# Attention: the values of a key tile weighed in one go of 512 columns behind every second step

### What does this kernel compute?

```python
def _L2_attn_ref(x, Wq, Wk, Wv):
    H, hd = 16, D // 16
    q, k, v = ...                      # (N, H, S, hd)
    energy = jnp.einsum('nhqd,nhkd->nhqk', q, k)
    attn = jax.nn.softmax(energy / jnp.sqrt(jnp.float32(hd)), axis=3)
    out = jnp.einsum('nhql,nhld->nhqd', attn, v)
    return out.transpose(0, 2, 1, 3).reshape(N, S, D)
```

### What does the change do?

One `weigh` per key tile multiplies all 512 query columns; it stands behind steps 2, 4 and 6, and for the last key tile behind step 0 of the next unit. Semaphore counts are halved to match. The turn of the next maxima moves from step 2 to step 3.

```diff
-            sp.wait_ge(S["at_pv"], 2 * NT * NU)
+            sp.wait_ge(S["at_pv"], NT * NU)
...
-            def weigh(u, kt, half):
+            def weigh(u, kt):
 
                 b, g = u // NG, u % NG
-                q0 = half * (L // 2)
-                if kt == 0 and half == 0 and u:
+                if kt == 0 and u:
                     pe.wait_ge(S["at_os"], u)
                 pe.wait_ge(S["at_p"], 16 * u + 4 * kt + 4)
                 for j in range(4):
                     c = (kt * NH + 4 * g + j) * VW
-                    mm = pe.matmul(bank[6][32 * j:32 * j + 32, q0:q0 + L // 2], VA[b][:, c:c + 32],
-                                   PT[kt % 2][j][:, q0:q0 + L // 2], start=(kt == 0 and half == 0),
-                                   stop=(kt == NT - 1 and half == 1))
+                    mm = pe.matmul(bank[6][32 * j:32 * j + 32, :], VA[b][:, c:c + 32], PT[kt % 2][j],
+                                   start=(kt == 0), stop=(kt == NT - 1))
                 mm.then_inc(S["at_pv"], 1)
...
-                        if i >= 2:
-                            weigh(u, i // 2 - 1, i % 2)
-                        elif u:
-                            weigh(u - 1, 3, i)
-                        if i == 2 and u + 1 < NU:
+                        if i % 2 == 0 and i:
+                            weigh(u, i // 2 - 1)
+                        elif i == 0 and u:
+                            weigh(u - 1, 3)
+                        if i == 3 and u + 1 < NU:
                             turn_max(u + 1)
...
-                for half in range(2):
-                    weigh(NU - 1, 3, half)
+                weigh(NU - 1, 3)
...
             def take_out(u):
-                act.wait_ge(S["at_pv"], 2 * NT * (u + 1))
+                act.wait_ge(S["at_pv"], NT * (u + 1))
...
                         if n >= 8 and i % 4 == 0:
-                            act.wait_ge(S["at_pv"], 2 * (n // 4 - 1))
+                            act.wait_ge(S["at_pv"], n // 4 - 1)
```

### Where does the old version spend its time?

How to read it: one execution, slowest core, us unless ns; L and a number is a source line. 1 busy time by engine, 2 the same in 40 slices (tenths; PEclk the granted TensorE clock), 3 DMA queues, 4 the chain that set the end, 5 groups by cost and what they waited for, 6 DMA issues and landing times.

```text
span 806.4 us, 9675 instructions
## 1 busy us (share of the span) xinstructions
PE 678.7 (84%) x3642; PEld 346.6 (43%) x3642; DVE 465.5 (58%) x806; ACT 330.8 (41%) x567; POOL 179.8 (22%) x287
## 2 busy tenths in 40 slices
PE   6996697528589999797989999988998989898856
PEld 3554363305212232222222565655565546555523
DVE  3228956791798897898752465546244533453432
ACT  3346329604338878575675422222222212222211
POOL 5300410301711111010110745113111221131220
PEclk9999789759759999898895999999999999999977
DMA  8100000140624200000000000000000000000000
GB/s 334 52 0 2 5 1 0 23 56 1 79 44 80 44 2 3 2 2 2 2 3 1 13 1 1 1 0 1 0 1 1 0 14 1 0 1 2 13 13 14
DMA packets 10087, 16.39 MB, mean 20 GB/s; under 512 B 2920, under 2 KB 7720, under 8 KB 9528
## 3 DMA queue, kind: packets, MB, share of 16 engines
q1 hardware_dynamic: 8888, 14.18, 7.1%
q0 software_dynamic: 1152, 1.58, 1.6%
HBM read 8.02 MB, written 1.05 MB: 11 GB/s over the span
## 4 chain that ended last, share of the span: by engine, by line
PE 69%; DVE 17%; POOL 4%; ACT 4%; issue 3%; DMA 2%; SPq 0%; ACTq 0%; DVEq 0%
PE two L583 14%; PE bank L594 11%; PE bank L507 8%; PE bank L583 7%; DVE tiles L1094 6%; PE bank L495 6%; DVE mx L1295 5%; PE two L466 3%; PE bank L338 2%; POOL rstd L876 2%; PE bank L350 2%; PE bank L654 2%; PE bank L344 2%; ACT tiles L787 1%; PE two L350 1%
## 5 line engine op out<-in xcount | busy, mean ns | idle before, releaser
L787 ACT ACTIVATE tiles<-bank 128x512 f32<-128x512 f32 x256 | 141.3, 596 | 73.2 <-PE bank L495 72.1
L1295 DVE TENSOR_REDUCE mx<-two 128x2 f32<-128x1024 f32 x128 | 151.8, 1217 | 23.4 <-PE two L466 22.8
L583 PE MATMUL two<-xF,gu 128*128 128x512 f32 x256 | 119.1, 609 | 0.0
L876 POOL TENSOR_TENSOR tiles<-QS,tiles 128x512 f32<-128x512 f32 x32 | 44.8, 1401 | 217.5 <-DVE QS L1094 217.3
L507 PE MATMUL bank<-tiles,VA 128*32 128x256 f32 x1024 | 88.5, 421 | 0.0
L803 ACT ACTIVATE KS<-two 128x512 f32<-128x512 f32 x64 | 38.2, 597 | 119.5 <-PE two L583 119.5
L1094 DVE TENSOR_TENSOR tiles<-tiles 128x512 f32<-128x512 f32 (+2 forms) x108 | 69.1, 684 | 25.0 <-ACT tiles L742 12.9
L1094 DVE TENSOR_TENSOR QS<-KS,two 128x512 f32<-128x512 f32 x48 | 32.5, 683 | 75.6 <-ACT KS L803 75.6
L876 POOL TENSOR_TENSOR rstd<-var,kc 128x4 f32<-128x4 f32 x28 | 35.9, 1297 | 175.0 <-DVE var L1098 174.9
L583 PEld LDWEIGHTS two<-xF,gu 128*128 128x128 f32 x256 | 48.6, 196 | 55.8 <-issue 55.6
L594 PEld LDWEIGHTS bank<-dn,QS 128*128 128x128 f32 (+1 forms) x512 | 65.8, 191 | 15.6 <-issue 15.4
(11 more groups left out here) (340 smaller groups left out, 948.0 us busy)
## 6 DMA issues: line engine op xcount, KB each, us to landing
tiles<-tiles SPq DMA_DIRECT2D x48, 64.0 KB
gu<-in_gu SPq DMA_DIRECT2D x2, 1376.0 KB, 14.1
dn<-in_dn SPq DMA_DIRECT2D x1, 1536.0 KB, 16.1
QS<-tiles SPq DMA_DIRECT2D x24, 64.0 KB
KS<-tiles POOLq DMA_DIRECT2D x24, 64.0 KB, 4.2
wb<-in_wb SPq DMA_DIRECT2D x1, 1344.0 KB, 9.8
xF<-in_xf SPq DMA_DIRECT2D x4, 256.0 KB, 4.0
out<-tiles SPq DMA_DIRECT2D x4, 256.0 KB, 2.0
```

The source lines that it names most:

```text
L583: mm = pe.matmul(bank[2 * (n % 3) + s][0:cn, :], gu[:, s, e, c0:c0 + cn], x_(b), start=True, stop=True)
L787: act.activation(PT[(i // 4) % 2][i % 4], bank[4 + i % 2][:, :], ACT.Exp, scale=float(HD) ** -0.5).then_inc(S["at_p"], 1)
L876: return pool.tensor_tensor(out, a, b_, op)
L1295: dve.reduce_max(dst, two[i % 2][:, :, :], AX.X).then_inc(S["at_max"], 1)
```

### What were the times without the change?

| what | value |
|---|---|
| median of 3 runs | 806.83 us |
| profiled execution: own time, span | 808.24 us, 806.4 us |
| TensorE busy | 678.7 us, 84% |
| VectorE busy | 465.5 us, 58% |
| ScalarE busy | 330.8 us, 41% |
| mean granted TensorE clock | 0.902 of full |
| weighing (L507), busy | 88.5 us in 1024 instructions |
| granted clock, 240 to 320 us | 1.00 |
| VectorE busy, 340 to 360 us | 19.04 of 20 us |

### Faster or slower?

New time over old: 1.011, so slower.

The changed kernel takes 817.71 us (median of 8 runs, 814.14 to 823.05), the kernel before 809.14 us (8 runs, 806.69 to 812.53): a ratio of 1.011, with a 95% interval of 1.0074 to 1.0146. It is slower by 1.1%. The prediction was 815.5 us in a range of 805 to 826, with slower by over 1% as the likeliest of the three.

A forecast was written before the change was run, and what follows sets the result against it. No engine is full; the exchange of TensorE and ScalarE through two PSUM banks sets the pace. A quiet unit loses 0.66 us; about 13 units' worth adds 8.7 us, giving 815.5 us, 805 to 826 in 8 of 10 cases.

The forecast's parts named there:

- slower by over 1%: Whole kernel: this outcome got a chance of 0.49, against 0.36 for within 1% and 0.15 for faster by over 1%.
- The pair of steps: Exponentials in attention: ScalarE runs dry about 0.7 us a pair, which takes 2.86 us, 0.41 more; 1.64 for a unit's four.
- The block's length: Weighing on TensorE: doubled, it takes about 0.98 to 1.1 us; halved instructions save at most 0.15 us a pair.
- What is given back: Attention unit: the take-out's 0.46 us wait goes, turns of maxima and output hide where TensorE waits; a quiet unit takes 12.04.
- The count of units: Attention, 16 units: VectorE holds some and hides their loss; about 13 units' worth of 0.66 us gives 8.7 us.
- The other side: Attention: TensorE's instruction count, turns and take-out stall set units, exchange smooth; near 797 us; faster by over 1% had 0.15.

### Why was the prediction right?

**The main cause.** The weighing of a key tile, put in one block behind every second step, comes between the second and the third exponential of a pair of steps, and TensorE and ScalarE hand the scores for those exponentials to each other through only two banks of PSUM, the memory that TensorE writes to. During the block (1.00 us) ScalarE runs out of input for about 0.7 us; in the step without weighing TensorE has nothing else to do and waits for ScalarE, about 0.5 us in a step without a turn. A quiet unit of attention (one without further turns in its last step) went from 11.38 to 12.00 us with the granted clock at 1.00 in both kernels. It is the place and not the width: with each block made of matmuls of 256 columns as before, the unit took 12.02 us and the kernel 818.42 us, against 817.71 for the change and 808 to 809 for the kernel before. And it goes with the length of the exponentials: with exponentials (and maxima) on a quarter of the columns the change shortened attention by 6.15 us instead of lengthening it by 4.14. TensorE's waits for VectorE did not grow (9.3 us before, 7.9 after).

**The pair of steps: right.** The prediction followed the waits through one pair and got 2.86 us against 2.45. The trace shows pairs of 2.79 to 2.93 us outside the take-out. With 0.6 us for the take-out the prediction put a quiet unit at 12.04 us; it is 12.00. One reading is off and touches no sum: the pair from which it took the 2.45 us, at 277.18, has three exponentials and then the take-out. The four exponentials (2.19 us from 275.15) and the 0.26 us of idling behind them are those of the pair ahead of it, which takes 2.45 us too.

**The block's length: right in size, wrong in origin.** It expected 0.98 to 1.1 us for a doubled weighing and counted the saving to fewer instructions. The block takes 1.00 us, but in matmuls of 256 columns, 16 instructions for 8, it takes 1.01. What was saved, 0.13 us a key tile, is that there is one block where there were two of 0.57. The runs do not show what the 0.13 us is. The Trainium skill says, in "TensorEngine Tiling (Array Packing)", section Tiling Modes, that a change of the tiling mode (of how the array is split into smaller ones) drains TensorE. Each of the weighing's matmuls goes into 32 rows of a bank and those around it do not, so one block has one change in and out less than two; the 0.13 us agree with that rule, without proving it. The same page of the Trainium skill, section Performance Considerations, gives each matmul about 60 cycles of overhead. No such cost shows here: halving the number of weighing matmuls saved 0.01 us a block.

**What is given back: right, but counted short.** The prediction let the take-out's wait go and hid the turns of the maxima and of the output in the step in which TensorE waits. The take-out's wait of 0.46 us is gone. The pair with the turn of the output took 3.04 us before, against 2.45 without a turn, and takes 2.93 after, against 2.91. Put back behind the weighing, the turn of the maxima alone costs 0.17 us a unit (12.17 against 12.00). The prediction counted these two turns only. The turn of the residual's input falls into such a step as well, so the three units that have it lost 0.03 to 0.04 us and not 0.66.

**The count of units: too high.** The prediction took 0.66 us for about 13 units and put that at 8.7 us (13 times 0.66 is 8.6). Only the first three intervals from take-out to take-out show the loss of a quiet unit (0.61 to 0.62). With those of the hidden turn near zero, 0.30 to 0.42 in the three in which TensorE turns the normalised rows, 0.32 and 0.80 with the routing, and -0.05 and -0.06 in the first two with the router's logits, 13 intervals lost 4.1 us. The prediction saw VectorE hide the loss from 340 to 360 us; the two intervals there lost 0.03 us, by the hidden turn, and 0.42. The last two, 0.94 more and 0.91 less, cancel, and how much of either is the change is not shown: their granted clock was 0.90 and 0.50 before, 0.76 and 0.74 after.

The medians differ by 8.6 us all the same, so the nearness of the total to 8.7 is in part luck. Of it, the two profiled executions, at nearly the same mean clock (0.902 and 0.903), show 5.9 us of span: 4.0 to the last take-out (443.02 and 446.98), and 1.9 behind it, where the program is the same. There the first 157 us ran at a clock of 0.98 in both; in the next 75 us it was 0.98 before and 0.93 after. The rest is found between executions: those of the changed kernel had mean granted clocks of 0.889 to 0.903, those of the kernel before 0.894 to 0.914, and for both the longer ones are mostly those with the lower clock. At nearly the same clock they still differ by about 7 us: the kernel before took 806.69 to 811.10 us in eight executions at 0.898 to 0.900 (median 808.9), the changed one 815.32 to 815.96 in three at 0.899. So attention accounts for 4.1 us, and what makes the rest stays open; whether the added waits of TensorE move the clock was not tried.

**The other side.** The prediction's rival was a kernel near 797 us, if TensorE's own instructions, the turns and the take-out's stall set the units and the exchange with ScalarE stays smooth. It does not stay smooth with full exponentials: the score matmuls that wait for one went from 15 to 52. With exponentials and maxima on a quarter of the columns the change did win, 770.33 us against 775.22.

### What carries over to other kernels?

When two engines pass work through two buffers in program order, merging a side task into bigger, rarer blocks saves its entry costs but can starve the other engine while the block runs (here for 0.7 us, with a block of 1.00), and the idle step later waits in turn: follow one period by hand, with start-to-start times, before counting instructions. Fill the step that waits with whatever else must be done (here the turns), and count every task that can go there. Then multiply a per-unit loss only by the units that the trace shows to be held by that exchange, not by all of them.

### What did the runs show that was not expected?

The number of matmuls in the weighing did not matter: 16 instructions of 256 columns or 8 of 512, each into one of four groups of 32 rows, held TensorE 1.01 and 1.00 us. The split into two blocks did: 2 times 0.57 us. And a short exponential is dear: on 128 columns one took 0.28 us, where on 512 it took 0.597, so a quarter of the columns cost nearly half.
